# Six local-attention layers: inverse norms by square root and reciprocal, key sums and scalings on GpSimd, projections first, row sums from the exponentials

### What is the reference?

```python
HEADS, DIM_HEAD, WINDOW, QK_SCALE = 16, 64, 32, 8.0

def l2norm(t):
    return t / jnp.maximum(jnp.linalg.norm(t, axis=-1, keepdims=True), 1e-12)

def attn_layer(x, Wqkv, qs, ksc, Wo):           # x: 128 tokens x 128
    q, k, v = jnp.split(x @ Wqkv, 3, -1)        # each 128 x (16 heads x 64)
    ...
    q = l2norm(q) * qs
    k = l2norm(k) * ksc
    q = q * cos * scale + rotate_half(q) * sin * scale
    k = k * cos / scale + rotate_half(k) * sin / scale
    # softmax(q k^T * QK_SCALE) over the own and the previous window, causal band
    out = local_attention(q, k, v)
    return out @ Wo

def ffn_layer(x, g, bln, W1, b1, W2, b2):
    xn = (x - mu) / jnp.sqrt(var + 1e-05) * g + bln
    a, gate = jnp.split(xn @ W1 + b1, 2, -1)
    return a * jax.nn.gelu(gate, approximate=False) @ W2 + b2
```

### What does the change do?

GpSimd's power goes; ScalarE takes the square root of the sums of squares, GpSimd floors the norm and VectorE inverts it. The sums of the key terms and their scaling go from VectorE to GpSimd. TensorE does all projections of a layer ahead of the first turn. The exponentials also leave their row sums, which the reciprocals now read in place of the 65th column of the products. The first group of probabilities is stored by VectorE in place of ScalarE. ScalarE loads the table of Sqrt behind the feed-forward of a layer, and so three tables in a layer where it loaded two. The diff, without the lines that declare semaphores:

```diff
@@ -40,7 +40,7 @@
 IN_DUM, ATTN_DUM, MOMENTS_DUM = 2, 2, 7
 QK_SCALE, MASKED = 8.0, -1e30
 LN_EPS = 1e-5
-NORM_FLOOR2 = 1e-24
+NORM_FLOOR = 1e-12
 VWF = HD_F + 1
 VWS = HD_S + 1
 
@@ -1240,7 +1240,7 @@
     PARTS = [(0, 4), (4, 4), (8, 4), (12, 2), (14, 2)]
     NP = len(PARTS)
 
-    P_BY_DVE, P_BY_ACT = (1, 2), (0, 3, 4)
+    P_BY_DVE, P_BY_ACT = (0, 1, 2), (3, 4)
 
     TURNS = [(0, 4, 1), (4, 2, 2), (6, 1, 3), (7, 1, 4)]
     NT = len(TURNS)
@@ -1256,9 +1256,13 @@
         self.x0 = core.sb("x_before", [P, D])
         self.xsT = core.sb("xsT", [P, S])
 
-        self.sq, self.t1, self.t2, self.sm = ([work[:, 2 * k + i] for i in range(2)] for k in range(4))
+        self.sq, self.t1 = [work[:, i] for i in range(NG)], [work[:, NG + i] for i in range(2)]
+        self.t2 = [work[:, NG + 2 + i] for i in range(2)]
+        self.sm = [core.sb(f"qk_rotated{i}", [P, 2 * G, HD_F]) for i in range(2)]
         self.kn = [core.sb(f"k_norm{i}", [P, G, HD_F]) for i in range(2)]
-        self.ssq, self.ssc = ([core.sb(f"{n}{i}", [P, 2 * G]) for i in range(2)] for n in ("ssq", "ssq_floor"))
+        self.ssq, self.norm, self.normc = ([core.sb(f"{n}{i}", [P, 2 * G]) for i in range(NG)]
+                                           for n in ("ssq", "norm", "norm_floor"))
+        self.z = [core.sb(f"row_sums{i}", [P, G]) for i in range(NG)]
         self.rn = [core.sb(f"rn{i}", [P, 2 * G]) for i in range(NG)]
 
         self.qT = [core.sb(f"qT{i}", [P, 2, S]) for i in range(2)]
...
@@ -1336,36 +1340,50 @@
                                     core.lvec[:, first:first + 4 * HD_F].rearrange("p (k e) -> p k e", k=2),
                                     ALU.mult).then_inc(self.rot_ready, 1)
 
-        def floor(heads, i, m):
-            pool.wait_ge(self.ssq_ready, m)
-            nc.gpsimd.tensor_scalar(self.ssc[i][:, heads], self.ssq[i][:, heads], NORM_FLOOR2, None, ALU.max).then_inc(
-                self.ssc_ready, 1)
-            pool.wait_ge(self.ssc_ready, m)
+        def floor(n, g):
+            pool.wait_ge(self.norm_ready, n + 1)
+            nc.gpsimd.tensor_scalar(self.normc[g][:, :], self.norm[g][:, :], NORM_FLOOR, None, ALU.max).then_inc(
+                self.normc_ready, 1)
+
+        def sum_terms(n, g, kind):
+            i, hs = g % 2, slice(kind * G, (kind + 1) * G)
+            pool.wait_ge(self.t_ready, n + 1)
+            if g >= 2:
+                pool.wait_ge(self.kn_ready if kind else self.q_turned, n - 1)
+            nc.gpsimd.tensor_tensor(self.sm[i][:, hs, :], self.t1[i][:, hs, :], self.t2[i][:, hs, :],
+                                    ALU.add).then_inc(self.sm_ready, 1)
+
+        def keys_by_norm(n, g):
+            i = g % 2
+            pool.wait_ge(self.sm_ready, 2 * n + 1)
+            pool.wait_ge(self.rn_ready, n + 1)
+            if g >= 2:
+                pool.wait_ge(self.k_turned, n - 1)
+            nc.gpsimd.tensor_tensor(self.kn[i][:, :, :], self.sm[i][:, G:, :], along(self.rn[g][:, G:], HD_F),
+                                    ALU.mult).then_inc(self.kn_ready, 1)
 
         pool.wait_ge(core.lvec_in, 16)
         pool.wait_ge(core.tab_rest_in, 16)
         rotation(0)
         self.ln.pool_rstd(pool, LOCAL_IN - 1)
         for l in range(DEPTH):
-            for g in range(NG):
-                n, i = NG * l + g, g % 2
-                m = self.halves_done(l, g)
-                if g == 0:
-                    floor(slice(G, 2 * G), i, m - 1)
-                else:
-                    floor(slice(0, 2 * G), i, m)
-
-                nc.gpsimd.tensor_tensor(self.rn[g][:, G:], self.ssc[i][:, G:], core.mhalf[:, 0:G],
-                                        ALU.pow).then_inc(self.rn_ready, 1)
-                pool.wait_ge(self.t_ready, n + 1)
-                if g >= 2:
-                    pool.wait_ge(self.q_turned, n - 1)
-                nc.gpsimd.tensor_tensor(self.sm[i][:, 0:G, :], self.t1[i][:, 0:G, :], self.t2[i][:, 0:G, :],
-                                        ALU.add).then_inc(self.sm_ready, 1)
-                if g == 0:
-                    floor(slice(0, G), i, m)
-                nc.gpsimd.tensor_tensor(self.rn[g][:, 0:G], self.ssc[i][:, 0:G], core.mhalf[:, 0:G],
-                                        ALU.pow).then_inc(self.rn_ready, 1)
+            n0 = NG * l
+            floor(n0, 0)
+            sum_terms(n0, 0, 1)
+            keys_by_norm(n0, 0)
+            sum_terms(n0, 0, 0)
+            floor(n0 + 1, 1)
+            sum_terms(n0 + 1, 1, 1)
+            keys_by_norm(n0 + 1, 1)
+            sum_terms(n0 + 1, 1, 0)
+            floor(n0 + 2, 2)
+            floor(n0 + 3, 3)
+            sum_terms(n0 + 2, 2, 1)
+            keys_by_norm(n0 + 2, 2)
+            sum_terms(n0 + 2, 2, 0)
+            sum_terms(n0 + 3, 3, 1)
+            keys_by_norm(n0 + 3, 3)
+            sum_terms(n0 + 3, 3, 0)
             if l + 1 < DEPTH:
                 rotation(l + 1)
             self.ln.pool_rstd(pool, LOCAL_IN + l)
@@ -1404,7 +1422,7 @@
         def turn_q(g):
             if g >= 1:
                 pe.wait_ge(self.q_stored, n0 + g)
-            pe.wait_ge(self.sm_ready, n0 + g + 1)
+            pe.wait_ge(self.sm_ready, 2 * (n0 + g) + 2)
             sm = self.sm[g % 2][:, :, :].rearrange("p h e -> p (h e)")
             for c in range(2):
                 last = nc.tensor.transpose(self.turned_q[:, c * S:(c + 1) * S], sm[:, c * P:(c + 1) * P], ident)
@@ -1513,37 +1531,37 @@
         project_first(1)
         project_first(0)
         project(self.piece_bank[1], 1, self.qk_proj)
+        project(self.piece_bank[2], 2, self.qk_proj)
         project(self.vbank[0], NG, self.v_proj)
-        project(self.piece_bank[2], 2, self.qk_proj)
-        turn_q(0)
-        turn_k(0)
+        project(self.piece_bank[3], 3, self.qk_proj)
         if l > 0:
 
             pe.wait_ge(self.x_summed, 2 * l)
         project(self.vbank[1], NG + 1, self.v_proj)
+        turn_k(0)
+        turn_q(0)
         scores(0)
+        turn_k(1)
         turn_q(1)
-        turn_k(1)
-        project(self.piece_bank[3], 3, self.qk_proj)
         scores(1)
         turn_p(0)
+        turn_k(2)
         turn_q(2)
-        turn_k(2)
         values(0)
         scores(2)
+        turn_p(1)
         turn_k(3)
         turn_q(3)
-        turn_p(1)
         scores(3)
         scores(4)
         values(1)
         turn_p(2)
+        turn_y(0)
+        values(2)
         turn_p(3)
-        turn_y(0)
         turn_p(4)
-        values(2)
+        output(0, 1)
         values(3)
-        output(0, 1)
         values(4)
         turn_y(1)
         turn_y(2)
@@ -1601,6 +1619,7 @@
         nc, core = self.nc, self.core
         n0, p0, t0 = NG * l, self.NP * l, self.NT * l
         if l == 0:
+            core.load_act_table(ACT.Sqrt)
             act.wait_ge(self.xs_ready, 1)
             nc.scalar.copy(self.xsT[:, :], core.bank[0][:, 0:S]).then_inc(self.xsT_ready, 1)
         else:
@@ -1611,14 +1630,16 @@
 
         def square(g):
             act.wait_ge(self.qk_proj, self.halves_done(l, g))
-            if g >= 2:
-                act.wait_ge(self.ssq_ready, self.halves_done(l, g - 2))
-            nc.scalar.square(self.sq[g % 2][:, :, :], self.piece[g]).then_inc(self.sq_ready, 1)
+            nc.scalar.square(self.sq[g][:, :, :], self.piece[g]).then_inc(self.sq_ready, 1)
 
         def square_first(kind):
             act.wait_ge(self.qk_proj, self.halves_done(l, 0) - kind)
             nc.scalar.square(self.sq[0][:, kind * G:(kind + 1) * G, :], self.piece[0][:, kind, :]).then_inc(
                 self.sq_ready, 1)
+
+        def norm(g):
+            act.wait_ge(self.ssq_ready, n0 + g + 1)
+            nc.scalar.activation(self.norm[g][:, :], self.ssq[g][:, :], ACT.Sqrt).then_inc(self.norm_ready, 1)
 
         def store_v(i):
             act.wait_ge(self.v_proj, 2 * l + i + 1)
@@ -1649,7 +1670,8 @@
             for j in range(n):
                 h = first % G + j
                 last = nc.scalar.activation(core.prob[g][:, h * S:(h + 1) * S], self.scores[k][:, j * S:(j + 1) * S],
-                                            ACT.Exp, bias=self.nb[k % 2][:, j:j + 1], scale=self.rn[g][:, h:h + 1])
+                                            ACT.Exp, bias=self.nb[k % 2][:, j:j + 1], scale=self.rn[g][:, h:h + 1],
+                                            accum_out=self.z[g][:, h:h + 1])
             last.then_inc(self.exp_ready, 1)
 
         def store_p(k):
@@ -1669,20 +1691,22 @@
         square_first(1)
         square_first(0)
         square(1)
+        norm(0)
+        square(2)
+        norm(1)
+        square(3)
         store_v(0)
+        norm(2)
+        store_k(0)
         store_q(0)
-        store_k(0)
-        if l > 0:
-            core.load_act_table(ACT.Exp)
-        square(2)
+        norm(3)
+        core.load_act_table(ACT.Exp)
         store_v(1)
+        store_k(1)
         store_q(1)
-        store_k(1)
         exponent(0)
-        square(3)
-        store_p(0)
+        store_k(2)
```

(74 more changed lines are left out.)

### What does the profiler show before the change?

The page is one execution under the profiler, slowest core; times in us unless marked ns, Lnnn a source line. Parts: engine busy times, 40 slices in busy tenths (PEclk is TensorE's granted clock), DMA queues, the critical chain, the costliest instruction groups (busy, mean ns, idle before and its releaser), DMA issues.

```text
span 291.4 us, 4438 instructions; the slowest of 8 cores (286.8 to 291.4 us)
## 1 busy us (share of the span) xinstructions
PE 254.9 (87%) x1425; PEld 172.0 (59%) x1425; DVE 193.0 (66%) x520; ACT 156.8 (54%) x414; POOL 101.9 (35%) x143
## 2 busy tenths in 40 slices
PE   5996899898897788989889988988898988998895
PEld 2483365796464445765467636863586556664683
DVE  1556992224822489747985599649975798569863
ACT  2341893334422158634983488527863588248841
POOL 3047000000201079205940297008900593039500
PEclk9799997999977999999999999999999999999999
DMA  7999999103700000000000900072004500000000
GB/s 166 190 325 347 281 291 290 45 0 105 261 0 0 0 2 2 1 2 0 0 2 7 358 0 2 0 241 127 0 0 153 213 0 3 0 0 3 0 2 10
DMA packets 3623, 24.98 MB, mean 86 GB/s; under 512 B 656, under 2 KB 1296, under 8 KB 2192
## 3 DMA queue, kind: packets, MB, share of 16 engines
q1 hardware_dynamic: 3456, 24.44, 26.8%
q10 hardware_dynamic: 144, 0.26, 0.3%
HBM read 24.63 MB, written 0.07 MB: 85 GB/s over the span
## 4 chain that ended last, share of the span: by engine, by line
PE 41%; DVE 29%; issue 16%; POOL 6%; ACT 4%; DMA 1%; POOLq 0%; DVEq 0%
DVE diff_own_keys L1748 5%; PE banks L158 5%; PE banks L1474 4%; DVE diff_own_keys L1765 4%; PE banks L1574 3%; PE banks L1508 3%; PE banks L919 3%; DVE diff_own_keys L1756 3%; DVE diff_own_keys L1754 3%; PE banks L929 2%; DVE k_norm L1774 2%; DVE ssq L1732 2%; PE banks L1397 2%; PE banks L1492 2%; PE banks L1438 2%
## 5 line engine op out<-in xcount | busy, mean ns | idle before, releaser
L194 POOL TENSOR_TENSOR ln_rstd<-ln_var_eps,minus_half 128x1 f32<-128x1 f32 x12 | 6.6, 548 | 125.2 <-DVE ln_var_eps L190 125.2
L1651 ACT ACTIVATE prob<-banks,exp_bias,rn 128x128 f32<-128x128 f32 x96 | 36.1, 458 | 3.4 <-DVE exp_bias L1790 3.0
L158 PE MATMUL banks<-band_bf,ident_bf 128*128 128x512 bf16 x132 | 37.7, 414 | 0.0
L1438 PE MATMUL banks<-own_kT,qT 128*128 128x256 f32 x96 | 26.8, 395 | 3.1 <-ACT qT L1632 2.7
L1367 POOL TENSOR_TENSOR rn<-ssq_floor,minus_half 128x4 f32<-128x4 f32 x24 | 29.0, 1209 | 0.5
L1358 POOL TENSOR_TENSOR rn<-ssq_floor,minus_half 128x4 f32<-128x4 f32 x24 | 24.9, 1038 | 2.0
L1474 PE MATMUL banks<-v,probT 128*128 128x65 f32 x192 | 24.5, 271 | 0.8 <-ACT probT L1659 0.8
L1474 PEld LDWEIGHTS banks<-v,probT 128*128 128x128 f32 x192 | 23.8, 192 | 2.3 <-issue 1.9
L1438 PEld LDWEIGHTS banks<-own_kT,qT 128*128 128x128 f32 x96 | 16.3, 189 | 13.7 <-ACT qT L1632 8.2
L1341 POOL TENSOR_SCALAR ssq_floor<-ssq 128x8 f32<-128x8 f32 (+1 forms) x30 | 8.1, 270 | 37.2 <-DVE ssq L1737 34.8
L158 PEld LDWEIGHTS banks<-band_bf,ident_bf 128*128 128x128 bf16 x132 | 14.1, 109 | 11.4 <-issue 4.1
(11 more groups left out here) (253 smaller groups left out, 549.0 us busy)
## 6 DMA issues: line engine op xcount, KB each, us to landing
w_local<-in_w_local SPq DMA_DIRECT2D x4, 2585.5 KB, 22.3
moe_weights_in_out<-in_w_local SPq DMA_DIRECT2D x2, 2585.5 KB, 11.6
moe_weights_in_out<-in_moe_w SPq DMA_DIRECT2D x4, 1024.0 KB, 17.2
layer_vectors<-in_layer_vectors SPq DMA_DIRECT2D x1, 1152.0 KB, 23.8
w_taylor<-in_w_taylor SPq DMA_DIRECT2D x2, 512.0 KB, 8.1
w_cross<-in_w_cross SPq DMA_DIRECT2D x1, 514.0 KB, 24.2
w_diff<-in_w_diff SPq DMA_DIRECT2D x1, 384.0 KB, 7.1
vectors<-in_vectors SPq DMA_DIRECT2D x1, 324.5 KB, 10.8
```

Of the source, the lines that this page charges most:

```text
L158: self.nc.tensor.matmul(self.bank[bank][:, :], self.identb[:, :], self.maskb[:, :], start=True, stop=True)
L1438: last = nc.tensor.matmul(self.scores[k][:, h * S:(h + 2) * S], self.qT[g % 2][:, c, :], self.kz[g % 2][:, c, :, :], start=False, stop=(h ...
L1651: last = nc.scalar.activation(core.prob[g][:, h * S:(h + 1) * S], self.scores[k][:, j * S:(j + 1) * S], ACT.Exp, bias=self.nb[k % 2][:, j: ...
```

### How fast was the old version?

| | |
|---|---|
| median of 3 runs | 293.58 us (293.41 to 294.06) |
| span of the profiled execution, slowest core (core 6); it has no time of its own beside the three above | 291.4 us |
| spans of the 8 cores | 286.8 to 291.4 us |
| TensorE, matmul | 254.9 us busy (87%) |
| VectorE | 193.0 us busy (66%) |
| ScalarE | 156.8 us busy (54%) |
| GpSimd | 101.9 us busy (35%) |
| mean granted TensorE clock, slowest core | 0.977 |

### What was predicted before the run?

VectorE was taken to bound the layer's opening, TensorE and the last exponentials its end, with the longer key chain costing more than VectorE gains: 293.6 + 2.5 + 6 = 302 us, range 290 to 309.

### What happened to the run time?

Run time went up by 4.9%.

The changed kernel takes 307.19 us in the median (307.09 to 309.44, 4 runs), the kernel before 293.5 us beside it (292.83 to 294.06): a ratio of 1.0494, with a 95% interval of 1.0459 to 1.0528. It is 13.7 us slower. (Rows 2 are called the third layer's ahead; they are of the fourth of the six.)

The account below looks back on a forecast made before the run.

Parts of the forecast that it names:

- VectorE bounds the opening, and the change relieves it: Layer's opening: VectorE, busy 8.27 of 9.20 us, sets the pace; key sums and scaling, 0.64 us per group, leave it.
- The longer chain over GpSimd makes the first keys late, and ScalarE waits for them: Layer's opening: first keys ready about 1.3 us later, ScalarE waits, so the first exponential starts about 1.3 us later.
- The Sqrt load holds ScalarE's half of xsT for 0.5 us in five layers: After the Gelus: Sqrt load and its dummy (1.5 us) delay ScalarE's half of xsT 0.5 us, five layers, 2.5 us.
- The third part starts 1.2 us later, as its keys are turned behind the second probabilities: Attention: third part, its keys turned behind the second part's probabilities, starts about 1.2 us behind 211.99.
- the term was said to shrink: Layer's end: of the third part's delay, about 1.0 to 1.4 us arrive in each of six layers, 6 to 8 us.
- The tail, called unchanged: Layer's end: TensorE's tail after the third part was taken as unchanged by the change.
- 6 for the rest of the layers: Six layers: the later third part costs 6 to 8 us at the layers' ends; the sum used 6.
- The first term: Start of five layers: the Sqrt load's delay of ScalarE's half of xsT, 2.5 us in the sum.
- VectorE's slack: Whole kernel: VectorE's slack may give some time back, so the sum's lower end, 302 us, was taken.
- The strongest other side: Whole kernel: if VectorE's work alone sets the pace, about 2.5 us a layer saved, 281 us; faster had chance 0.19.

### Why was the prediction right in its direction and 5 us short?

The forecast was 302 us, within 290 to 309, and slower; 307.19 us was measured.

**The main cause.** The change relieved VectorE and GpSimd, but its own order let ScalarE and TensorE wait for each other and gave ScalarE more to do. A layer at full clock went from 31.32 to 33.27 us. Taken off one after another in this order, the 1.95 us are: 0.91 us for turning the fourth keys and queries behind the second probabilities (with those two turns alone put ahead again the layer took 32.36 us and the kernel 300.1 to 301.0); 0.10 for the new order of TensorE's tail (32.26 with it back too); 0.45 for the row sums of the exponentials (31.81 with them out too). The Sqrt load, left out by itself, gave 0.33 us. The last 0.16 us are not assigned: the roots themselves, the projections put first and the first probabilities stored by VectorE were never taken back by themselves. In another order the parts change, as they hide each other: the sums first give 0.40 us, then the turns 0.54 and the tail 0.52. Either way TensorE's order of work is the largest part, 1.0 us of the 1.95. To it comes the clock: in 9 of 48 layers TensorE, idle more than before, fell to 1.2 GHz for 6.8 us, at 2.35 us a time; with its waits filled by useless products no layer fell, and the cores' mean span was 2.7 us shorter. The idle waits are needed for the drops, but 39 layers had the same waits and kept the clock; why those nine fell is open.

**VectorE bounds the opening, and the change relieves it.** Right in this: with the key sums and scalings put back on VectorE, all else as changed, VectorE had no gap, ScalarE waited 2.00 and 1.48 us for it, and the kernel took 336.8 to 340.9 us. Of the kernel before it was not shown: in the 9.20 us in which VectorE was busy for 8.27, TensorE was busy for 8.24.

**The longer chain over GpSimd makes the first keys late, and ScalarE waits for them: 1.3 us.** This step failed. The first keys were scaled 0.56 us later than before (5.01 against 4.45 us into the layer), not 1.3, and TensorE turned them 0.22 us behind that, right behind its last projection. ScalarE did not wait for them: it was busy for 4.40 of the 4.50 us ahead of the first exponential, as the squares of the fourth group, which used to come behind the first exponentials, the roots, and then the Exp load stand there now. Before that it had waited 0.74 us for VectorE's second sums of squares. The first exponential came 0.58 us later (9.85 against 9.26 us). The forecast of the wait was near to a true one, though: in a first layer without the Exp load the first exponential came only 0.42 us earlier, and then ScalarE did wait, 0.67 us, for the second keys. Of the 0.58 us nothing was left further down: with the order of the turns and the tail put back and the row sums read from the 65th column again, the second and third sets started within 0.12 us of the old times.

**The Sqrt load holds ScalarE's half of xsT for 0.5 us in five layers.** The mechanism was right, and the size was 0.33 us: in the kernel without the Sqrt load and the root the layers were shorter by that much. The Trainium skill ("ScalarE: Activation LUTs", "What ACT_TABLE_LOAD costs") puts a load at about 1283 ns, and this trace agrees with 1.28 us; it adds about 1380 ns of drain to each switch, and here the measurement decides against that: the load began 0.02 us behind the last Gelu (200.79 + 0.97, then 201.78), and the next instruction 0.01 us behind the load (201.78 + 1.28, then 203.07). By that page's drain, an estimate, the copy of xsT would have come 1.4 us later still.

**The third part starts 1.2 us later, as its keys are turned behind the second probabilities.** The size came out, 1.32 us (17.73 against 16.41), and in part by luck: the named mechanism is 0.91 us of it (16.82 with those turns put back), and another 0.36 us are the row sums of the exponentials (16.46 without them too), which the forecast did not name. The 0.91 us are still the largest single cost of the change. Also, the term was said to shrink to 1.0 to 1.4 us at the layer's end; 1.61 us arrived, since ScalarE's eight last exponentials took 3.55 us where they had taken 3.05.

**Terms that were missing.** The readings of the accumulator: the diff shows the new output of the exponential, but the forecast gave it no price; 0.45 us a layer. The tail, called unchanged though the diff reorders it, cost 0.10 us with the sums and 0.52 without them. And the clock: about 2.6 us for a core in the mean. The sum had 2.5 us for the Sqrt load and 6 for the rest of the layers, 8.5 in all. Measured, the load is five times 0.33 us, 1.7, and the layers come to 11.4 us with it (5 x 1.95 + 1.61); the clock adds 2.6. The first term was too large and the others too small, so it is by luck that the sum came as near as 5 us. The range held because its width covered the missing terms, and taking the sum's lower end for VectorE's slack was a mistake: VectorE's freed time turned into idle time.

**The strongest other side, 281 us if VectorE alone sets the pace.** (2.5 us in each of six layers would be 279; 281 has five.) VectorE did lose 20 us of busy time, and none of it shortened the kernel: even with the turns, the tail and the row sums of the 65th column put back a layer took 31.81 us against 31.32, and the Sqrt load is 0.33 of that difference. The first exponential still waited for ScalarE's own work, and close behind that for the keys.

### What carries over to other kernels?

When work is moved off the busiest engine, read the next engine's timeline ahead of it: here ScalarE was 0.1 us from full in the 4.5 us ahead of its first exponential, and the work put there moved it back by 0.58 us. In an engine that works in order, place what waits for the newest result (the turn of fresh probabilities) behind what another engine needs next (the turn of ready keys); that one swap was worth 0.91 us in each layer. Two costs on different engines can hide each other, so take them out together as well as one by one before either is called free.

### What did the runs show of the hardware?

- An exponential of 128x128 with a row sum shows in the trace as two instructions: the readings take 0.20 to 0.24 us each, overlapping the next exponential, and the start of one to the next goes from 0.34 to 0.44 us, though the exponential itself takes 0.46 us in either kernel.
- The granted TensorE clock fell to its lower level of 1.2 GHz behind 6.8 us in which TensorE was busy for 4.26, with no gap between its products over 0.74 us. It did so in 9 of 48 layers, all of which had such a stretch; where the stretch was filled with useless products it did so in none. The Trainium skill ("TensorE: Matmul & The Clock Gate", "What's actually happening") says the throttled state is the default and activity releases it, with two levels and nothing between; the rows agree, at 1.00 ahead of the drop and 0.51 over the 6.9 us that hold it.
- The scaling of the keys, with a broadcast factor, took 0.83 us on VectorE beside GpSimd's additions (with the keys put back there), and 0.61 us on GpSimd in the changed kernel. The Trainium skill ("GPSIMD Engine Reference", "Specifications") says that VectorE's instructions with two SBUF inputs contend with GpSimd; the rows agree: in the kernel before the same work on VectorE took 0.42 us where GpSimd was at a power, 0.87 us beside an addition of its, and 0.64 us in the mean.
